# State-space stage: the rows of summed decays made by transposing each head's copied sums

## The chip, the cores and the metric

The kernel runs on one core of a Trainium2 chip. The metric is the device time of one execution in microseconds (us). Before the change it is 9991.08 us, the median of three runs (9980.09 to 9994.36).

## What is computed

The program is a four-layer model of 128 features and 2048 tokens, all in fp32. Only the mixer of the first layer matters here. It projects the tokens, passes `x` through a short convolution, and runs a linear recurrence in 16 heads of 16 channels with 64 states each:

```python
def _ssm_scan(x, dt, B_mat, C_mat, delta_param):
    delta = jax.nn.softplus(dt + delta_param[None, None, :])
    a_bar = jnp.exp(-delta * jnp.abs(dt))
    ...
    def step(h, inp):
        a_t, x_t, b_t, c_t = inp
        h = a_t[:, :, None, None] * h + x_t[..., None] * b_t[:, :, None, :]
        y_t = jnp.einsum('bhds,bhs->bhd', h, c_t)
        return (h, y_t)
    ...
```

The result is multiplied by a gate, divided by its root mean square and projected back. The other seven stages (expert layers, a memory, dense blocks, a quantized MLP, a second recurrence) are not touched.

## The kernel before

Every stage is written by hand: each engine (TensorE, VectorE, ScalarE, SyncE) has its own program, and semaphores order them. Each engine works its queue strictly as written. Nothing is planned by a tool.

`stage_ssm` handles the recurrence in chunks of 128 tokens, in a loop of 16 passes (`nc.Fori(0, NT)`, L387). A chunk is not run token by token: with `la` the logarithm of a token's decay in each head and `s` its running sum over the chunk, the decay from token j to token i is exp(s_i − s_j). A pass has two blocks, with a barrier after each, and a clearing barrier of all engines at its end.

The first block (L390 to L460) projects the chunk: L399 (`dt`), L400 (gate), L403 and L408 (B and C, transposed layout), L412 (B again, other layout), L415 (two transposes of `x`). VectorE computes `la` [128 tokens x 16 heads] at L449 and L451.

The second block (L464 to L602) is the one that changes. On TensorE, in the order of its queue:

- L481 multiplies `la` with `c.upto`, the triangle of ones: `p_col` [128 x 16], each token's running sum `s` for each head. VectorE copies it to `scol` (L546, semaphore `scol_read`).
- A loop over four groups `q` of four heads. Each has the **rows** (L488): for a head, `p_row[m, i] = s_i` in every partition m. They are made as a matmul of the head's column of `la`, broadcast over 128 columns, with `c.upto`. Then the **scores** (L496): B and C of the head, 64 states deep. From group 2 on the rows wait for `diff_done` of the group two before (its PSUM bank) and the scores for `mix_done`; behind the scores comes the **own part** (L477) of the group two before: four products of 16 columns.
- After the loop: the carried part (L503, 32 columns each), own parts 2 and 3, the state product (L510, 32 columns), two transposes of `y` (L517) and the output projection (L521).

VectorE waits for the rows of a group, takes the last column (`slast`, L551) and subtracts `scol` (L554, four times, into `dec`). ScalarE takes exp (L528). VectorE masks (L562) and multiplies with the scores (L565, `mix_done`). The order on VectorE is differences 0, 1, mix 0, differences 2, mix 1, differences 3, mix 2, mix 3.

A product of two fp32 operands is two instructions on TensorE, each with a weight load of its own; a transpose is one.

Of the kernel before, what the change touches and what calls it, by code (L numbers as in the profile page):

```python
# [10 lines left out]
P = 128  # L11
# [313 lines left out]
def head_at(q, r):  # L325

    return 8 * (q // 2) + 2 * r + q % 2
# [12 lines left out]
def stage_ssm(nc, c, x, h, xc, w_b, w_c, w_dt, w_gate, w_out, delta, gate):  # L340
# [6 lines left out]
    with Stage(nc, "ssm") as st:  # L347
# [9 lines left out]
        z, za, sp_in, sa, se, la, scol, slast, we, es, el = [  # L357
            st.sb(n, P, HEADS) for n in "z za sp_in sa se la scol slast we es el".split()]
# [7 lines left out]
        start = st.sem("start")  # L366
        with nc.Block() as block:
            @block.scalar
            def _(act):

                nc.scalar.preload_act_table_set("natural_log_exp_and_others")
# [7 lines left out]
        scol_done, srow_done, score_done, diff_done, dec_done, mix_done, scol_read, last_read = [  # L379
            st.sem(n) for n in "scol_done srow_done score_done diff_done dec_done mix_done scol_read last_read".split()]  # L380
# [6 lines left out]
        with nc.Fori(0, NT) as i:  # L387
# [76 lines left out]
            with ExitStack() as banks, nc.Block() as block:  # L464
                p_row, p_sc = [[banks.enter_context(nc.psum_tensor(f"ssm_ps_{n}{k}", [P, 4, P], F32))
                                for k in range(2)] for n in ("row", "sc")]
# [3 lines left out]
                @block.tensor  # L470
                def _(pe):
                    def own_part(q):

                        pe.wait_ge(mix_done, q + 1)
                        for r in range(4):
                            hd = head_at(q, r)
                            last = nc.tensor.matmul(p_y[:, hd * DH:(hd + 1) * DH], dec[:, 4 * q + r], xt[:, hd * DH:(hd + 1) * DH],  # L477
                                                    start=True, stop=True)
                        return last

                    nc.tensor.matmul(p_col[:, 0:HEADS], c.upto, la[:], start=True, stop=True).then_inc(scol_done, 1)  # L481
                    for q in range(4):

                        if q >= 2:
                            pe.wait_ge(diff_done, q - 1)
                        for r in range(4):
                            hd = head_at(q, r)
                            last = nc.tensor.matmul(p_row[q % 2][:, r], la[:, hd:hd + 1].broadcast_to([P, P]), c.upto,  # L488
                                                    start=True, stop=True)
                        last.then_inc(srow_done, 1)  # L490
                        if q >= 2:
                            pe.wait_ge(mix_done, q - 1)
                        for r in range(4):
                            hd = head_at(q, r)
                            rows = slice((hd % 2) * DS, (hd % 2 + 1) * DS)
                            last = nc.tensor.matmul(p_sc[q % 2][:, r], bt[rows, hd // 2], ct[rows, hd // 2],  # L496
                                                    start=True, stop=True)
                        last.then_inc(score_done, 1)
                        if q >= 2:
                            own_part(q - 2)  # L500
                    for pair in range(8):
                        cols = slice(pair * 2 * DH, (pair + 1) * 2 * DH)
                        last = nc.tensor.matmul(p_in[:, cols], ct[:, pair], state[:, cols], start=True, stop=True)  # L503
                    last.then_inc(inter_done, 1)
                    own_part(2)
                    own_part(3).then_inc(y_done, 1)
                    pe.wait_ge(xw_ready, 1)
                    for pair in range(8):
                        cols = slice(pair * 2 * DH, (pair + 1) * 2 * DH)
                        last = nc.tensor.matmul(p_st[:, cols], bk[:, pair * P:(pair + 1) * P], xw[:, cols],  # L510
                                                start=True, stop=True)
                    last.then_inc(state_done, 1)

                    pe.wait_ge(diff_done, 4)
                    pe.wait_ge(y_scaled, 1)
                    for k in range(2):
                        last = nc.tensor.transpose(p_row[0][:, k], y[:, k * P:(k + 1) * P], c.ident)  # L517
                    last.then_inc(turned, 1)
                    pe.wait_ge(turned_read, 1)
                    for k in range(2):  # L520
                        last = nc.tensor.matmul(p_row[1][:, 0], w_out[:, k], yt[:, k], start=(k == 0), stop=(k == 1))  # L521
                    last.then_inc(out_done, 1)
# [1776 lines left out]
```

## Time and profile before

| what | value |
|---|---|
| median of three runs | 9991.08 us |
| profiled execution, its own time | 9990.35 us |
| its span, first to last instruction | 9988.6 us |
| TensorE busy | 8463.7 us (85%) |
| VectorE busy | 7765.6 us (78%) |
| ScalarE busy | 5797.0 us (58%) |
| state-space loop, 16 passes | 91.1 to 674.2 us |
| mean granted clock of TensorE, whole span | 0.944 |

In the profile, PE is TensorE's matmul side and PEld its weight loads, DVE is VectorE, ACT ScalarE. "L488" is a line of the kernel. The granted clock is given as a share of full speed: 1.0 is 2.4 GHz, 0.5 is 1.2 GHz. Times are counted from the start of the span. An entry `ssm_ps_row<-top_constants,ssm_la` names what an instruction writes and reads. A few matmul records can be missing, and the ends of matmuls are modelled.

### The profile page before, as it was taken

The page shows a single profiled execution, that of the slowest core. Times are in us where ns is not written, and L with a number is a line of the kernel's source. Part 1 is how long each engine was busy: PE and PEld are TensorE (multiplying, and loading weights), DVE is VectorE, ACT ScalarE, POOL GpSimd, SP SyncE. Part 2 cuts the span into 40 slices and gives each one's busy share as a digit, 9 for nine tenths or more (in the row PEclk, how much of TensorE's full clock was granted, in tenths as well). Part 3 has the DMA queues.
Part 4 walks back from the last instruction along what each step waited for, and adds up shares of the span by engine and source line. Part 5 has one row for each costly group of instructions (what it writes and reads, how often), then busy time and mean ns, then how long its engine had stood idle before and what let it go on. Part 6 is the DMA issues. An engine that isn't in the chain of part 4 may idle for free. (4 is left out here: it accounts for less than half of the span.)

```text
span 9988.6 us, 146827 instructions
## 1 busy us (share of the span) xinstructions
PE 8463.7 (85%) x27582; PEld 4580.6 (46%) x27582; DVE 7765.6 (78%) x50227; ACT 5797.0 (58%) x36367; POOL 0.2 (0%) x4
## 2 busy tenths in 40 slices
PE   6879589825888888888888888888888888888886
PEld 5763344413444444444444444444444444444442
DVE  4543333367888888888888888888888888888884
ACT  2113144314666666667666667666667666666661
POOL 0000000000000000000000000000000000000000
PEclk8769699868999999999999999999999999999998
DMA  0000000000000000000000000000000000000000
GB/s 26 0 17 0 3 13 10 6 0 23 26 18 18 18 18 18 26 18 18 18 18 18 26 18 18 18 18 18 26 18 18 18 18 19 25 18 18 18 9 12
DMA packets 22072, 165.26 MB, mean 17 GB/s; under 512 B 5742, under 2 KB 10134, under 8 KB 12246
## 3 DMA queue, kind: packets, MB, share of 16 engines
q1 hardware_dynamic: 17803, 152.03, 3.9%
q14 instruction: 678, 5.55, 0.2%
q10 hardware_dynamic: 3403, 4.59, 0.1%
q8 instruction: 188, 3.08, 0.1%
HBM read 154.50 MB, written 2.11 MB: 16 GB/s over the span
## 5 line engine op out<-in xcount | busy, mean ns | idle before, releaser
L1869 PE MATMUL scan_carr<-top_constants 128*128 128x512 f32 x12288 | 5779.8, 606 | 0.0
L1869 PEld LDWEIGHTS scan_carr<-top_constants 128*128 128x128 f32 x12288 | 2179.2, 191 | 1959.7 <-issue 1959.7
L1865 PE MATMUL scan_carr<-scan_hist,top_constants 128*128 128x32 f32 x4096 | 836.8, 287 | 793.4 <-DVE scan_hist L2009 793.4
L1862 PEld LDWEIGHTS scan_carr<-top_constants 128*128 128x128 f32 x4096 | 778.4, 190 | 1048.8 <-issue 1048.8
L1865 PEld LDWEIGHTS scan_carr<-scan_hist,top_constants 128*128 128x128 f32 x4096 | 609.2, 188 | 1020.4 <-DVE scan_hist L2009 1020.4
L1910 ACT ACTIVATE scan_in_act<-scan_to_act 128x16 f32<-128x16 f32 x2048 | 344.1, 168 | 992.5 <-DVE scan_to_act L1978 992.5
L2009 DVE SCALAR_TENSOR_TENSOR scan_hist<-scan_rec,scan_ug 128x32 f32<-128x32 f32 x2048 | 394.2, 192 | 450.9 <-ACT scan_rec L1922 366.8
L1897 ACT ACTIVATE scan_to_dve<-scan_to_act 128x16 f32<-128x16 f32 x2048 | 344.1, 168 | 680.5 <-DVE scan_to_act L1963 680.5
L1862 PE MATMUL scan_carr<-top_constants 128*128 128x32 f32 x4096 | 623.6, 234 | 69.5 <-PEq L54 69.5
L1963 DVE TENSOR_TENSOR_SCAN scan_to_act<-scan_power 128x48 f32<-128x48 f32 x2048 | 546.0, 267 | 103.2
L1976 DVE TENSOR_TENSOR scan_pairs<-scan_to_dve,scan_units 128x32 f32<-128x32 f32 x4096 | 577.8, 183 | 0.0
L1793 DVE SCALAR_TENSOR_TENSOR scan_drive<-scan_rows,l3a_dtx,scan_eps 128x64 f32<-128x64 f32 x2048 | 517.4, 280 | 0.2 <-DMA scan_rows<-recurrence_rows 0.2
L1878 ACT ACTIVATE scan_t<-scan_rec 128x16 f32<-128x16 f32 x2048 | 442.2, 216 | 78.3 <-PEq L54 13.1
L1978 DVE TENSOR_TENSOR_SCAN scan_to_act<-scan_pairs 128x32 f32<-128x32 f32 x2048 | 477.3, 233 | 0.0
L1884 ACT ACTIVATE scan_csq<-scan_carr 128x32 f32<-128x32 f32 x2048 | 405.0, 198 | 120.1 <-PE scan_carr L1865 1.8
L1939 DVE TENSOR_TENSOR scan_v<-scan_hist,top_constants 128x32 f32<-128x32 f32 x2048 | 398.2, 194 | 78.9 <-PEq L54 2.9
L1985 DVE TENSOR_TENSOR scan_g<-scan_gu,scan_drive 128x32 f32<-128x32 f32 x2048 | 395.2, 193 | 71.7
L1943 DVE TENSOR_TENSOR scan_vm<-scan_v,scan_drive 128x64 f32<-128x64 f32 x2048 | 447.7, 219 | 0.0
L1942 DVE TENSOR_TENSOR scan_vsq<-scan_v 128x32 f32<-128x32 f32 x2048 | 392.9, 192 | 70.1 <-DVE scan_v L1939 0.2
L1981 DVE TENSOR_TENSOR_SCAN scan_to_act<-scan_pairs 128x32 f32<-128x32 f32 x2048 | 425.3, 208 | 0.0
L1966 DVE TENSOR_TENSOR scan_units<-scan_dots,scan_to_dve 128x64 f32<-128x64 f32 x2048 | 422.6, 206 | 0.0
L1880 ACT ACTIVATE scan_in_act<-scan_t 128x16 f32<-128x16 f32 x2048 | 383.9, 187 | 64.5
(628 smaller groups left out, 13951.4 us busy)
## 6 DMA issues: line engine op xcount, KB each, us to landing
scan_rows<-recurrence_rows SPq DMA_DIRECT2D x64, 2048.0 KB, 7.0
l_packed<-in_L_attn SPq DMA_DIRECT2D x8, 774.5 KB, 4.1
top_constants<-in_constants SPq DMA_DIRECT2D x1, 2239.0 KB, 11.2
l0f_w<-in_L_ffn_W SPq DMA_DIRECT2D x1, 2048.0 KB
l0f_w<-in_L_ffn_W ACTq DMA_DIRECT2D x1, 2048.0 KB
mod_w<-in_L_wmod SPq DMA_DIRECT2D x4, 384.0 KB, 4.8
l0a_w_in<-in_L_attn_W_in SPq DMA_DIRECT2D x1, 1160.0 KB, 5.4
top_x<-in_x ACTq DMA_DIRECT2D x1, 1024.0 KB, 10.2
```

Source lines behind the costliest of these rows:

```text
L1793: return nc.vector.scalar_tensor_tensor(out=drive[b][:, r].rearrange("p k n -> p (k n)"), in0=rows[b][:, r, 1:3].rearrange("p k n -> p (k ...
L1862: nc.tensor.matmul(carr[s % 2][:, 0:32], c.mean, c.eps32, start=True, stop=False)
L1865: nc.tensor.matmul(carr[s % 2][:, 0:32], c.mean, hist[b][:, r].rearrange("p c n -> p (c n)"), start=False, stop=True).then_inc(carrier, 1)
L1869: nc.tensor.matmul(carr[(s + 1) % 2][:], c.mean, c.square, start=True, stop=True)
L1878: nc.scalar.activation(t2[:], rec[:], ACT.Square, bias=-1.0).then_inc(t2_ready, 1)
L1884: nc.scalar.activation(flat(csq), carr[s % 2][:, 0:32], ACT.Square).then_inc(csq_ready, 1)
L1943: nc.vector.tensor_tensor(vm[:].rearrange("p k c n -> p k (c n)"), over(flat(v), 2), drive[b][:, r], ALU.mult).then_inc(vm_ready, 1)
L1963: nc.vector.tensor_tensor_scan(w, factor, summand, 0.0, ALU.mult, ALU.add).then_inc(w_ready, 1)
L1966: nc.vector.tensor_tensor(flat4(units), flat4(dots), over(rv, 4), ALU.mult).then_inc(units_ready, 1)
L1976: nc.vector.tensor_tensor(twice, over(mag, 2), over(units[:, k, 0], 2), ALU.add).then_inc(p_ready, 1)
L1978: nc.vector.tensor_tensor_scan(s_floor, pairs[:, 0, 0:32], pairs[:, 0, 32:64], 0.0, ALU.mult, ALU.add).then_inc(s_ready, 1)
L1981: nc.vector.tensor_tensor_scan(s_dir, pairs[:, 1, 0:32], pairs[:, 1, 32:64], 0.0, ALU.mult, ALU.add).then_inc(s_ready, 1)
```

## The change

TensorE first waits until VectorE has copied the sums (`scol_read`). Then each head's rows are a transpose of that head's column of `scol`, broadcast over 128 columns, instead of a matmul of its column of `la` with the triangle. The rest of the stage stays as it is.

```diff
                     nc.tensor.matmul(p_col[:, 0:HEADS], c.upto, la[:], start=True, stop=True).then_inc(scol_done, 1)
+                    pe.wait_ge(scol_read, 1)
                     for q in range(4):
 
                         if q >= 2:
                             pe.wait_ge(diff_done, q - 1)
                         for r in range(4):
                             hd = head_at(q, r)
-                            last = nc.tensor.matmul(p_row[q % 2][:, r], la[:, hd:hd + 1].broadcast_to([P, P]), c.upto,
-                                                    start=True, stop=True)
+                            last = nc.tensor.transpose(p_row[q % 2][:, r], scol[:, hd:hd + 1].broadcast_to([P, P]), c.ident)
                         last.then_inc(srow_done, 1)
```

## Rows read from the trace of the kernel before

**Rows 1.** Busy time by stage: start:end, length, busy us (instructions) by engine, clock, DMA

```profile
91.10:674.20 583.10, 488.50 (x2848) 437.65 (x2848) 316.17 (x895) 116.25 (x288) 0.00 (x0) 0.74 0.00 0
2252.00:9800.00 7548.00, 6634.45 (x20728) 3445.88 (x20728) 6691.29 (x47874) 5141.90 (x35236) 0.00 (x0) 0.99 0.05 19
```

**Rows 2.** Timeline, first pass: start, length, engine, line, instruction, [idle before <- releaser]

```profile
100.20 0.38 PE L415 MATMUL ssm_ps_x<-top_constants,ssm_xcc 128*128 128x128 f32 x2
101.73 0.37 PE L481 MATMUL ssm_ps_col<-ssm_la,top_constants 128*128 128x16 f32 x2 [1.14 <-PEq L390]
101.94 1.14 PE L488 MATMUL ssm_ps_row<-top_constants,ssm_la 128*128 128x128 f32 x8
102.13 0.17 DVE L546 COPY ssm_scol<-ssm_ps_col 128x16 f32<-128x16 f32 x1 [0.71 <-PE ssm_ps_col L481]
103.19 0.16 DVE L551 COPY ssm_slast<-ssm_ps_row 128x4 f32<-128x4 f32 x1 [0.88 <-PE ssm_ps_row L488]
...
105.29 0.16 DVE L551 COPY ssm_slast<-ssm_ps_row 128x4 f32<-128x4 f32 x1 [0.91 <-PE ssm_ps_row L488]
...
107.19 0.69 DVE L565 TENSOR_TENSOR ssm_dec<-ssm_dec,ssm_ps_sc 128x512 f32<-128x512 f32 x1
...
107.93 1.16 PE L496 MATMUL ssm_ps_sc<-ssm_ct,ssm_bt 64*128 64x128 f32 x8 [0.51 <-DVE ssm_dec L565]
...
109.93 1.14 PE L488 MATMUL ssm_ps_row<-top_constants,ssm_la 128*128 128x128 f32 x8
...
111.00 1.16 PE L496 MATMUL ssm_ps_sc<-ssm_ct,ssm_bt 64*128 64x128 f32 x8
...
118.40 3.60 PE L510 MATMUL ssm_ps_st<-ssm_xw,ssm_bk 128*128 128x32 f32 x16
```

**Rows 3.** Timeline of TensorE: the first matmul of five of the sixteen passes

```profile
128.50 0.61 PE L399 MATMUL ssm_ps_g<-l0a_w_in,ssm_hc 128*128 128x16 f32 x2 [4.28 <-DVE ssm_hc L437]
...
165.57 0.61 PE L399 MATMUL ssm_ps_g<-l0a_w_in,ssm_hc 128*128 128x16 f32 x2 [3.95 <-DVE ssm_hc L437]
...
199.52 0.61 PE L399 MATMUL ssm_ps_g<-l0a_w_in,ssm_hc 128*128 128x16 f32 x2 [3.93 <-DVE ssm_hc L437]
...
267.41 0.61 PE L399 MATMUL ssm_ps_g<-l0a_w_in,ssm_hc 128*128 128x16 f32 x2 [3.93 <-DVE ssm_hc L437]
...
307.43 0.61 PE L399 MATMUL ssm_ps_g<-l0a_w_in,ssm_hc 128*128 128x16 f32 x2 [3.94 <-DVE ssm_hc L437]
```

**Rows 4.** Busy time and clock after the fall in the first pass; around it in another

```profile
115.00:117.50 2.50, 2.50 (x13) 2.50 (x14) 1.26 (x5) 0.22 (x1) 0.00 (x0) 0.50 0.00 0
...
282.50:285.00 2.50, 2.00 (x17) 1.70 (x15) 2.40 (x8) 0.63 (x1) 0.00 (x0) 1.00 0.00 0
285.50:288.00 2.50, 2.50 (x12) 2.28 (x12) 0.90 (x5) 0.00 (x0) 0.00 (x0) 0.50 0.00 0
```

**Rows 5.** Timeline of TensorE in a pass of 40 us, around the fall

```profile
283.18 1.16 PE L496 MATMUL ssm_ps_sc<-ssm_ct,ssm_bt 64*128 64x128 f32 x8 [0.50 <-DVE ssm_dec L565]
284.26 1.07 PE L477 MATMUL ssm_ps_y<-ssm_xt,ssm_dec 128*128 128x16 f32 x8
285.18 2.01 PE L488 MATMUL ssm_ps_row<-top_constants,ssm_la 128*128 128x128 f32 x8
287.12 2.07 PE L496 MATMUL ssm_ps_sc<-ssm_ct,ssm_bt 64*128 64x128 f32 x8
```

**Rows 6.** Groups by line in the stage: count | busy us, mean ns | idle

```profile
L488 PEld LDWEIGHTS ssm_ps_row<-top_constants,ssm_la 128*128 128x128 f32 x512 | 64.2, 196 | 3.9
```

**Rows 7.** Instructions of line L415: ns min/median/max, first and last start

```profile
L415 PE MATMUL ssm_ps_x<-top_constants,ssm_xcc x32: 272/273/273, 100.2 to 649.8; 128*128 128x128 f32 x32
```

**Rows 8.** Sixteen transposes of a later stage: TensorE's timeline, then busy time and clock

```profile
2066.46 3.61 PE L1691 MATMUL fp_p_h<-top_constants,fp_hq 128*88 128x128 f32 x16 [24.66 <-PEq L1627]
...
2065.00:2070.00 5.00, 3.54 (x16) 3.00 (x16) 2.99 (x4) 0.00 (x0) 0.00 (x0) 0.50 0.00 0
2070.60:2070.80 0.20, 0.00 (x0) 0.00 (x0) 0.20 (x1) 0.00 (x0) 0.00 (x0) 1.00 0.00 0
```

## The prediction, made before the changed kernel was run

> **What bounds the kernel now.** I first read the stages [rows 1]. The scan from 2252 to 9800 us holds three quarters of the span and the change does not touch it. The state-space stage takes 583.1 us and keeps TensorE busy for 488.5 of them (84%), at a mean clock of 0.74 of full speed. So two things set this stage: TensorE's queue, and which of its two levels the clock has (1.0 is 2.4 GHz, 0.5 is 1.2 GHz).
>
> Then one pass of its loop (16 passes, 128 tokens each) in order of time [rows 2]. Who waits for whom, in the second block:
> - VectorE waits for the rows of sums at the first two groups of heads, 0.88 and 0.91 us; so it is free for the second from 105.29 − 0.91 = 104.38.
> - TensorE waits for VectorE once: 0.51 us ahead of the third group's scores at 107.93.
> - From 107.93 to the end of the state product at 122.0 (118.40 + 3.60) TensorE does not stop. The scores, own parts, rows, carried part and state product queue behind one another, and VectorE's last work hangs on their end.
>
> The matmuls that make the rows are therefore on the path for groups 0, 1 and 3. Those of group 2 are not, since TensorE waits after them anyway.
>
> Third, the length of a pass, between first matmuls of two passes [rows 3]. Three kinds exist: 199.52 − 165.57 = 33.95 us (six passes), 165.57 − 128.50 = 37.07 us (five of 37.0 to 37.4), and 307.43 − 267.41 = 40.02 us (four). The sixteenth has no successor. The work is the same in all. What differs is where the clock falls [rows 4]. In the first pass, and so in all short and middle ones, it falls late: it is 0.50 from 115.0 us on, 13 us after that pass's L481 at 101.73. In a long pass it is 1.00 until 285.0 and 0.50 from 285.5 on, close behind the third scores. In that long pass the fourth rows, the fourth scores, the carried part, three own parts and the state product run at 1.2 GHz [rows 5]: the last row group takes 287.12 − 285.18 = 1.94 us where it takes 111.00 − 109.93 = 1.07 us at 2.4 GHz [rows 2].
>
> **The change, part by part.**
>
> *Passes removed.* A group of rows is now 8 TensorE instructions, two for each fp32 matmul: 512 in 16 passes [rows 6], while a transpose is one instruction (32 at L415 for two in each of 16 passes [rows 7]). 256 of 512 go. A group costs 1.07 us now at full clock, 0.134 us an instruction. The price of a transpose has two ends. Below, the pair at L415: 0.38 us for both, 0.273 us for one, so 0.107 us apart [rows 2, 7]. Above, the 0.134 us of today, if the load of the new stationary column is what spaces them. I take 0.134, as all other 128-column work with a fresh stationary operand here has it. Four cost 0.54 us, a group saves 0.53 us (0.64 by the lower end). At half clock 16 transposes take 3.61 us [rows 8], (3.61 − 0.42) / 15 = 0.21 us each, 0.85 us a group against 1.94: 1.1 us saved.
>
> *Wait added.* TensorE waits for the copy of the sums (L546: 102.13 + 0.17 = 102.30). Queued behind it are all row groups and the scores, and VectorE waits for the first rows. TensorE has started within 0.05 us of a VectorE result (L565 ends 107.88, scores at 107.93 [rows 2]), so the first rows start at 102.35 where they start at 101.94: 0.41 us later. Ends of this cost: 0.37 us (no signal delay) and 0.6 us (if a load of 0.19 us comes first [rows 6]). No cover hides it, but four transposes end 0.53 us sooner, so group 0 nets −0.12 us.
>
> *Along the path, at an unchanged clock.* Group 0: −0.12 us. Group 1: another −0.53, so VectorE can take its rows at 105.29 − 0.65 = 104.64; VectorE is free from 104.38 [rows 2], so all of it counts. Sum −0.65 at the first mix, and the third scores start at 107.28. Group 2: nothing, TensorE's wait before those scores grows from 0.5 to 1.05 us. Group 3: −0.53 on a queue that doesn't stop, sum −1.2 us. Next late after that is VectorE, whose differences and mixes move forward by the same steps and whose 0.9 us of waiting at the second rows shrinks to 0.3; it still hides behind the queue. 16 × 1.2 = 19 us: 9990.35 − 19 = 9971 us (9967 by the lower end of a transpose). The copy that is transposed comes from the same matmul, no operation is added on VectorE, ScalarE or a DMA queue, and the two transposes at L517 keep their PSUM bank. Those have one answer: nothing.
>
> *The clock.* This is the part that decides. The four passes in which the clock fell early have the same look just before [rows 5]: TensorE had waited 0.50 us ahead of the third scores, and then ran the own part, eight instructions of 16 columns each, 0.9 us with little streaming. Only the row group and the scores (64 rows of the array) stream in that stretch. The change makes exactly this place thinner: the row group ahead of the wait has half its instructions, the wait doubles, and the row group behind it is halved as well. So I expect more passes to lose full speed there, some earlier still. Price: a long pass is 40.0 us, the other eleven average (6 × 33.95 + 5 × 37.1) / 11 = 35.4, so 4.6 us each. Both kinds lose 1.2 us by the sum above; in a long one the fall may come a group sooner, which puts one group of scores (2.07 us at half clock [rows 5] for 1.16 [rows 2]) at the slower level, about +1 us. So 34.2 us for a pass that keeps its clock, 39.8 us for a long one. With n long passes the sixteen take 547 + 5.6 n against 4 × 40.0 + 12 × 35.4 = 585 now. The present mix (n = 4) is near the sum without the clock; at n = 7 the change gains nothing; all sixteen is +52 us.
>
> I take n = 9: between the four of now and all, nearer the middle because the place that decides has lost a half of two of its streaming groups but not the scores. 547 + 50 = 597, +12.6 us: 9990.35 + 12.6 = 10003 us. The median of the runs shown is 9991.1, 0.7 us above the profiled execution, so it stands for both.
>
> A rule that speaks against the change has to be weighed. Do transposes count as work for the clock? [rows 8] say yes: after 24.7 us of idle TensorE nothing but 16 transposes ran (2066.46 to 2070.07), the clock was 0.50 until 2070.0 and 1.00 at 2070.6, where TensorE runs nothing. The same happens at all four such groups of that stage. The Trainium skill, "TensorE: Matmul & The Clock Gate", Part 4, states that the full clock does not engage for transpose mode because it does not count as busy in the same way. By that rule the row groups would be worth nothing to the clock and every pass would be a long one (the rival below). The trace disagrees at this place, so of the rival's 0.18 below only 0.03 are for it.
>
> **Rivals.**
> - *The clock stays as it is* (n = 4 or fewer). For it: full speed is also kept through idle TensorE from 100.6 to 101.7 [rows 2]. Against it: four passes already fall at the place that is thinned. Time: 9971 us, with 9967 as its low end.
> - *Every pass becomes long.* Place: the stretch between the second and the fourth row group; price 5.6 us a pass; from n = 11 it is slower by more than the 20 us that count. All sixteen: +52 us, 10042; with falls already at the second scores, another 1.2 us a pass, 10061. For it: two of three streaming groups there are halved. Against it: twelve of sixteen passes cross that place at full speed today and may have something to spare. This is the same time that the page's rule on transpose mode would give.
> - *The transpose doesn't do what it says*: a column broadcast with stride zero as stationary operand is issued as two instructions. Then only the wait stays, +0.41 us a pass, 16 × 0.41 = 7 us: 9997. Against it: the 32 instructions at L415 say one for one [rows 7].
>
> **How the numbers follow.** 0.2% of the time is 20 us, about what a measurement here can tell from no change. Chances: 5 to 10 long passes 0.42 (9980 to 10009, likeliest 10003); clock as before 0.15 (9971, on the border: 0.11 faster, 0.04 same); 11 to 15 long passes 0.22 (10014 to 10036); all long 0.18 (10042 to 10061); broken transpose 0.03. Faster 0.11, same 0.04 + 0.42 + 0.03 = 0.49, slower 0.22 + 0.18 = 0.40. The range runs from 9968 to 10050: below it lies only a part of the second case, above it half of the all-long one. The likeliest case alone is 9980 to 10009.
>
> **What the changed profile would show.** The rows' line as 256 instructions of 0.27 us, four to a group, 0.11 to 0.13 us apart. First transposes 0.6 us after L481, not 0.2. VectorE's wait at the first rows near 0.8 us, at the second near 0.3, at the fourth near 0.2. TensorE's wait before the third scores near 1 us. The scan's 7548 us unchanged. Passes of about 34 and 40 us with more of the latter; and the stage's mean clock under 0.74. It is wrong if the stage's clock stays at 0.74 or rises (then the first rival), if no pass is under 36 us (then the second), or if some other stage moves by more than a few us.

## The result: slower by 0.6%, and the profile after

The changed kernel takes 10051.55 us (four runs, 10044.73 to 10055.56) beside 9989.79 us (four runs, 9980.09 to 9994.36) of the kernel before: ratio 1.0062, 95% interval 1.0045 to 1.0080. The forecast was 10003, range 9968 to 10050. The profiled execution took 10050.1 us, its span 10048.3; before it was 9988.6, so 59.7 us have to be found. One execution below, of the run "first group by matmul", was in a slow state (10929.73 us at a mean clock of 0.721): its median of ten, 10008.74 us, is 10008.36 without it, and its ratio leaves it out. The added wait is line L482, the rows' line is L489 instead of L488, and all other lines named keep their numbers.

Stages first, as in [rows 1]. The state-space loop now runs from 89.8 to 736.2 us, and the scan is the same stretch moved by 59.7 us:

```profile
89.80:736.20 646.40, 550.54 (x2592) 486.18 (x2592) 318.25 (x895) 116.28 (x288) 0.00 (x0) 0.61 0.00 0
2311.70:9859.70 7548.00, 6634.57 (x20728) 3445.88 (x20728) 6691.33 (x47874) 5141.84 (x35236) 0.00 (x0) 0.99 0.05 19
```

The scan runs as it did, with the same instructions in the same 7548 us. The state-space loop takes 63.3 us more (646.4 against 583.1); what stands ahead of it and between it and the scan takes 1.3 and 2.3 us less. The loop runs 256 TensorE instructions fewer and still keeps TensorE busy for 62.0 us more, at a mean clock of 0.61 instead of 0.74. VectorE's and ScalarE's busy times there are within 2.1 us of what they were. The loss is TensorE's clock. The first matmuls of passes two to five, as in [rows 3]:

```profile
131.99 0.61 PE L399 MATMUL ssm_ps_g<-l0a_w_in,ssm_hc 128*128 128x16 f32 x2 [4.28 <-DVE ssm_hc L437]
173.78 0.61 PE L399 MATMUL ssm_ps_g<-l0a_w_in,ssm_hc 128*128 128x16 f32 x2 [3.95 <-DVE ssm_hc L437]
215.54 0.61 PE L399 MATMUL ssm_ps_g<-l0a_w_in,ssm_hc 128*128 128x16 f32 x2 [3.93 <-DVE ssm_hc L437]
253.50 0.61 PE L399 MATMUL ssm_ps_g<-l0a_w_in,ssm_hc 128*128 128x16 f32 x2 [3.93 <-DVE ssm_hc L437]
```

So passes of 41.8 us (173.78 − 131.99) and of 38.0 us (253.50 − 215.54). Of the fifteen that have a successor ten take 41.8 to 42.2 and five 37.9 to 38.0. None takes the 34 us of before. From the first to the sixteenth first matmul it is 608.0 us, where it was 549.4: 58.6 of the 63.3 us. The rest is the last pass.

Where the clock falls shows in the first pass. The timeline, as in [rows 2]:

```profile
100.28 0.37 PE L481 MATMUL ssm_ps_col<-ssm_la,top_constants 128*128 128x16 f32 x2 [1.14 <-PEq L390]
100.69 0.17 DVE L546 COPY ssm_scol<-ssm_ps_col 128x16 f32<-128x16 f32 x1 [0.70 <-PE ssm_ps_col L481]
100.92 0.65 PE L489 MATMUL ssm_ps_row<-top_constants,ssm_scol 128*128 128x128 f32 x4 [0.27 <-DVE ssm_scol L546]
101.50 1.16 PE L496 MATMUL ssm_ps_sc<-ssm_ct,ssm_bt 64*128 64x128 f32 x8
101.67 0.16 DVE L551 COPY ssm_slast<-ssm_ps_row 128x4 f32<-128x4 f32 x1 [0.81 <-PE ssm_ps_row L489]
...
102.58 1.02 PE L489 MATMUL ssm_ps_row<-top_constants,ssm_scol 128*128 128x128 f32 x4
103.53 2.07 PE L496 MATMUL ssm_ps_sc<-ssm_ct,ssm_bt 64*128 64x128 f32 x8
...
110.31 1.09 PE L489 MATMUL ssm_ps_row<-top_constants,ssm_scol 128*128 128x128 f32 x4
111.33 2.07 PE L496 MATMUL ssm_ps_sc<-ssm_ct,ssm_bt 64*128 64x128 f32 x8
...
121.89 3.60 PE L510 MATMUL ssm_ps_st<-ssm_xw,ssm_bk 128*128 128x32 f32 x16
```

And busy time and clock by window, as in [rows 4]:

```profile
101.00:102.00 1.00, 1.00 (x8) 0.83 (x9) 0.33 (x2) 0.00 (x0) 0.00 (x0) 1.00 0.03 8
103.00:105.50 2.50, 2.50 (x11) 1.98 (x9) 1.79 (x6) 1.16 (x2) 0.00 (x0) 0.50 0.00 0
```

The first scores run at 2.4 GHz (1.16 us), the second at 1.2 GHz (2.07 us). The fall comes 2.4 us behind L481. In the kernel before it came 13 us behind it in this pass. Over the sixteen passes it comes 1.4 to 2.7 us behind L481 in eleven and 7.8 to 8.1 us behind it in five. I call these **place 1** and **place 2**. Before, no pass fell at place 1 and four fell near place 2. TensorE idles 1.14 us ahead of L481 in both kernels. New right behind that are the wait (0.27 us of idle shown, first rows 0.64 us after L481 instead of 0.21) and a row group of 0.65 us instead of 1.14.

The rows' line, instruction by instruction:

```profile
L489 PE MATMUL ssm_ps_row<-top_constants,ssm_scol x256: 272/412/473, 100.9 to 718.9; 128*128 128x128 f32 x128
  DVE ssm_scol L546: 10.1, 32
```

256 instructions, 272 ns at full clock. The median of 412 ns says that most of them ran at half clock. The second line is the added wait: its 32 entries, 10.1 us in all, are 16 of TensorE's matmul side and 16 of its weight loads.

### The profile page after: what moved, and what is told of

The parts are those of the page before. It is cut to its first block and busy times, and to the rows that moved or that the text cites. A ratio compares the mean times of both kernels' runs of the same rounds, so it can differ in the third digit from the quotient of the medians.

```text
span 10048.3 us, 146315 instructions
## 1 busy us (share of the span) xinstructions
PE 8522.9 (85%) x27326; PEld 4628.1 (46%) x27326; DVE 7767.6 (77%) x50227; ACT 5796.9 (58%) x36367; POOL 0.2 (0%) x4
```

## Experiments

Of what changed three things could lose the clock: the wait (TensorE idles longer), the halved row groups (less streaming), and the transposes as a kind of instruction. The expectations call these theories C, A and B. A part of the edit alone, doubled or replaced tells them apart. "Passes" are the fifteen distances between first matmuls at L399 of the profiled execution. "Falls" are counted from that pass's sum of decays (L481, in some of these kernels a few lines on). The kernel before took 9974.58 us beside the first four experiments, 9974.82 beside the next four, and 9979.86 beside the last four; each ratio is taken against the kernel before that ran beside it.

**The wait alone.** Rows by matmul, as before; only the wait is added.

```diff
+                    pe.wait_ge(scol_read, 1)
                     for q in range(4):
```

> The rows are matmuls with the triangle as before; only TensorE's wait for the copied sums is added. Theory A (the clock falls earlier because half of the instructions that stream through TensorE are gone, whatever they are): the wait alone costs its 0.4 us a pass, +7 us, about 9997 us (9985 to 10015), clock falls mostly after 12 us behind L481. Theory B (transposes do not count for the clock): the same as A. Theory C (the added idle time of the wait is what loses the clock): most passes above 40 us, about 10050 us.

10053.15 us, ratio 1.0074 (1.0057 to 1.0091): as slow as the whole change, as theory C had it. The timeline of TensorE in its second pass, then busy time and clock around the fall:

```profile
139.23 0.37 PE L481 MATMUL ssm_ps_col<-ssm_la,top_constants 128*128 128x16 f32 x2 [1.15 <-PEq L390]
139.86 1.16 PE L489 MATMUL ssm_ps_row<-top_constants,ssm_la 128*128 128x128 f32 x8 [0.27 <-DVE ssm_scol L547]
140.95 1.42 PE L497 MATMUL ssm_ps_sc<-ssm_ct,ssm_bt 64*128 64x128 f32 x8
```

```profile
140.00:141.00 1.00, 1.00 (x9) 0.88 (x9) 0.00 (x0) 0.00 (x0) 0.00 (x0) 1.00 0.00 0
...
142.00:143.00 1.00, 1.00 (x5) 0.78 (x5) 0.32 (x2) 0.63 (x1) 0.00 (x0) 0.50 0.00 0
```

The wait moves the first rows to 0.63 us behind L481. The clock is gone 2.5 us behind it, with full row groups of eight matmul instructions. Nine of sixteen passes fall at place 1 (those with a successor take 45.6 us); the other seven keep the clock to +14.6 and beyond and take 34.8 to 35.1. So the wait alone makes place 1, and costs far more than 16 × 0.41 = 7 us. None falls at place 2: that one needs something else.

**Every transpose twice.** The change, with a wasted second copy of each transpose, so that a row group has eight instructions again.

```diff
                         for r in range(4):
                             hd = head_at(q, r)
-                            last = nc.tensor.transpose(p_row[q % 2][:, r], ...)
+                            for _ in range(2):
+                                last = nc.tensor.transpose(p_row[q % 2][:, r], ...)
```

> The changed kernel with every row transpose issued twice into the same place, so a group streams 8 instructions again, as before, but all of them transposes. Theory A: the clock holds as before the change, passes of 34 to 40 us, about 9997 us (9985 to 10020). Theory B: nothing of the clock comes back and each group takes 0.5 us (full clock) to 0.85 us longer, so 10060 to 10090 us. Theory C: like B, the wait is still there.

10015.71 us (10012.40 to 10042.09), ratio 1.0038 (1.0024 to 1.0052). This is a time that theory A named, but early falls stay, which theory A did not have. The profiled execution is the longest of the five; the first matmuls of its second, third and fourth pass:

```profile
137.17 0.61 PE L399 MATMUL ssm_ps_g<-l0a_w_in,ssm_hc 128*128 128x16 f32 x2 [4.28 <-DVE ssm_hc L437]
182.35 0.61 PE L399 MATMUL ssm_ps_g<-l0a_w_in,ssm_hc 128*128 128x16 f32 x2 [3.95 <-DVE ssm_hc L437]
216.74 0.61 PE L399 MATMUL ssm_ps_g<-l0a_w_in,ssm_hc 128*128 128x16 f32 x2 [3.93 <-DVE ssm_hc L437]
```

Two kinds, 45.2 and 34.4 us: the picture of the wait alone. Eight falls lie at place 1 (+1.8 to +2.6), eight at +14.6 or later, none at place 2. Doubled transposes hold the clock across place 2 just as matmuls do. So at place 2 the kind of instruction is not what loses it. That the median is 37 us under that of the wait alone while the profile is near it fits a count of early falls that differs between executions (10.8 us each); the other executions have no trace, so this stays an inference.

**Plain matmuls in the gap.** The change, with two fp32 matmuls of constants (four instructions) in each row group.

```diff
                             last = nc.tensor.transpose(p_row[q % 2][:, r], ...)
+                            if r % 2:
+                                last = nc.tensor.matmul(p_col[:, P:2 * P], c.ident, c.upto, start=True, stop=True)
```

> The changed kernel with two plain fp32 matmuls of 128 columns (constants, into an unused part of the bank of the column sums) added to the four transposes of each group: 4 transposes and 4 matmul instructions. Theory A: as before the change, about 9997 us (9985 to 10020). Theory B: half of the streaming that counted is back, so between, 10020 to 10060 us. Theory C: about 10060 us.

10035.48 us (10017.36 to 10047.74), ratio 1.0056 (1.0037 to 1.0075). Same picture: 45.2 and 34.4 us, falls at place 1 or from +14.6 on. Filling behind the wait removes place 2, but not place 1. The time lies where theory B had it (10020 to 10060). The passes don't bear theory B out: with four transposes and four matmul instructions in a group they are those of eight transposes in a group.

**Halved row groups, no wait, no transpose.** The kernel before, with rows for two heads of a group instead of four. The decays and last sums of the other two heads are taken from these, and `we` is the exponential of zero: that part of the computation is left out.

```diff
-                        for r in range(4):
+                        for r in range(2):
                             hd = head_at(q, r)
                             last = nc.tensor.matmul(p_row[q % 2][:, r], la[:, hd:hd + 1].broadcast_to([P, P]), c.upto, ...)
```

> The kernel of before, no wait and no transpose, but with rows made for two heads of each group only (4 instructions instead of 8); the other two heads use their rows, the last column is one head's for all four, and the weights of the state update are exp(0): the decays are partly left out, all VectorE and ScalarE instructions stay. Theory A: the clock falls as in the changed kernel, most passes above 40 us, 10035 to 10055 us. Theory B: no transposes, so the clock loses less: 9985 to 10025 us. Theory C: no wait, so only the shorter groups: about 9971 us.

10013.63 us, ratio 1.0038 (1.0025 to 1.0050), though half the rows are missing. That is a miss for theory A (10035 to 10055) and for theory C (about 9971); it lies in theory B's range (9985 to 10025), but no row of this kernel is a transpose. Its fourth pass around the fall (timeline of TensorE, then busy time and clock):

```profile
226.17 0.37 PE L481 MATMUL ssm_ps_col<-ssm_la,top_constants 128*128 128x16 f32 x2 [1.15 <-PEq L390]
226.38 0.69 PE L488 MATMUL ssm_ps_row<-top_constants,ssm_la 128*128 128x128 f32 x4
...
231.48 1.16 PE L496 MATMUL ssm_ps_sc<-ssm_ct,ssm_bt 64*128 64x128 f32 x8 [0.95 <-DVE ssm_dec L565]
232.56 1.06 PE L477 MATMUL ssm_ps_y<-ssm_xt,ssm_dec 128*128 128x16 f32 x8
```

```profile
232.00:234.00 2.00, 2.00 (x18) 1.86 (x16) 1.82 (x5) 0.63 (x1) 0.00 (x0) 1.00 0.00 0
...
236.00:238.00 2.00, 2.00 (x11) 2.00 (x11) 1.79 (x3) 0.28 (x3) 0.00 (x0) 0.50 0.00 0
```

Place 2 without a transpose in the row groups and without the wait: falls at +8.3 to +8.5 in twelve passes, at +1.6 to +2.4 in four. TensorE's idle ahead of the third scores has grown from 0.51 to 0.95 us, and the row groups are half as long; which of these two loses the clock at place 2 is not separated. The four at place 1 say that a halved first group can lose the clock there without the wait, though less often than the wait (nine passes). So either part of the change, alone, loses the clock.

**First group by matmul.** The change, but group 0 keeps its matmuls (and so needs no copied sums), and the wait moves ahead of group 1, where the copy is long done.

```diff
-                    pe.wait_ge(scol_read, 1)
                     for q in range(4):
+                        if q == 1:
+                            pe.wait_ge(scol_read, 1)
...
+                            if q == 0:
+                                last = nc.tensor.matmul(p_row[q % 2][:, r], la[:, hd:hd + 1].broadcast_to([P, P]), c.upto, ...)
+                            else:
+                                last = nc.tensor.transpose(p_row[q % 2][:, r], ...)
```

> The change without its wait at the first group: group 0 gets its rows by matmul as before, groups 1 to 3 by transposes, and the wait for the copied sums stands ahead of group 1, when the copy has long been made. Theory now, of two places: the wait loses the clock 1.4 to 2.7 us behind L481 (it did so in 9 of 16 passes of the run that adds the wait alone, at 45.6 us a pass against 34.8), and halved rows lose it near +8 us (37.5 to 38 us a pass). So here no fall, or at most 3, ahead of +3 us, nearly all at +8 us, 16 passes of 37.0 to 37.9 us: 20 to 35 us faster than the changed kernel, 0 to 1.004 of the kernel before. Rival: any transposes lose the clock early, then it stays at the changed kernel's time, 1.006.

10008.74 us, ratio 1.0026 (1.0016 to 1.0036). Place 1 is empty: no fall ahead of +5.9. Thirteen falls lie between +5.9 and +8.8, the other three at +12.7. This run takes the wait from its place and gives group 0 its eight instructions back, both at once. Place 2 stays, as expected. What I had not expected is a **place 3**, in three passes at +5.9 to +6.0 (41.1 us each), where TensorE waits for the first mix ahead of the third scores. In the fifth pass:

```profile
258.06 1.79 PE L501 MATMUL ssm_ps_sc<-ssm_ct,ssm_bt 64*128 64x128 f32 x8 [1.01 <-DVE ssm_dec L570]
```

**Two places filled.** The change, with a wasted matmul of 512 columns of constants (a filler) where TensorE idles ahead of L481, and the own part of group 0 given 96 moving columns, those that stream through TensorE, instead of 16 (what lies beyond the head's own is overwritten by the head it belongs to).

```diff
+                    pe.wait_ge(sp_a, 1)
+                    nc.tensor.matmul(p_g[:], c.ident, c.square, start=True, stop=True)
...
-                            last = nc.tensor.matmul(p_y[:, hd * DH:(hd + 1) * DH], dec[:, 4 * q + r], xt[:, hd * DH:(hd + 1) * DH],
+                            end = min(hd * DH + (96 if q % 2 == 0 and q in (0,) else DH), HEADS * DH)
+                            last = nc.tensor.matmul(p_y[:, hd * DH:end], dec[:, 4 * q + r], xt[:, hd * DH:end],
```

> The changed kernel with more streaming at the two places alone: one fp32 matmul of 512 columns of constants behind the last transposes of the first block, while VectorE still works there, and the first own part of the loop (L477, group 0) with 96 columns instead of 16, of which the later ones overwrite what is too much. Two-place theory: no falls ahead of +3 us and none near +8 us, so falls near +12 to +15 us as in the short passes, passes of 33 to 36 us, ratio 0.992 to 0.999. Rival (the clock falls for another reason, the wait's stall or the transposes themselves): passes of 38 and 42 us stay, ratio 1.005 to 1.01.

9990.35 us, ratio 1.0014 (1.0004 to 1.0024), a miss: I had expected 0.992 to 0.999. No fall at place 1, with the wait where the change has it, and only two at +7.8. Five of the sixteen fell at place 3, which I had not reckoned with.

**Wide operands on the kernel before.** No filler and no change of the rows. Own parts 0 and 2, the carried part and the state product get up to 96 moving columns instead of 16 and 32. The cut shows the carried part; the others are widened in the same way.

```diff
+                        cols = slice(pair * 2 * DH, min(pair * 2 * DH + 96, HEADS * DH))
                         last = nc.tensor.matmul(p_in[:, cols], ct[:, pair], state[:, cols], start=True, stop=True)
```

> The kernel before with wider moving operands where the clock falls late: own parts of groups 0 and 2, carried part and state product stream up to 96 columns instead of 16 or 32 (what is too much is overwritten by the next). 
9926.39 us (9925.56 to 9938.75), ratio 0.9950 (0.9934 to 0.9967), as expected. Timeline of TensorE in its first pass:

```profile
108.59 1.13 PE L478 MATMUL ssm_ps_y<-ssm_xt,ssm_dec 128*128 128x96 f32 x8
...
111.66 1.06 PE L478 MATMUL ssm_ps_y<-ssm_xt,ssm_dec 128*128 128x16 f32 x8
112.58 1.95 PE L505 MATMUL ssm_ps_in<-ssm_state,ssm_ct 128*128 128x96 f32 x16
...
116.15 1.95 PE L513 MATMUL ssm_ps_st<-ssm_xw,ssm_bk 128*128 128x96 f32 x16
```

Eight instructions of 96 columns take 1.13 us and eight of 16 columns 1.06: six times the columns for 7%. The clock now holds to +19.0 and later in every pass, and the state product takes 1.95 us instead of the 3.60 of [rows 2]. All passes take 32.2 to 34.0 us.

**The same on the changed kernel**, with the filler ahead of the sum of decays.

> The changed kernel with both: the filler matmul at the end of the first block and the wide operands of own parts 0 and 2, carried part and state product. Theory: with the clock held everywhere the change gives its 1.2 us a pass (19 us) on top of the wide kernel before: passes of 30.5 to 32.5 us, ratio 0.986 to 0.993, and 0.001 to 0.002 below the wide kernel before. Rival: the wait or the transposes lose the clock still: ratio above 0.998.

9979.40 us, ratio 1.0002 (0.9992 to 1.0012), a miss: it lies where the rival was, by which the wait or the transposes still lose the clock. Seven passes take 31.5 to 32.9 us, where the kernel before with wide operands takes 32.2 to 34.0, but six take 41.1 and two 38.0. Its third pass around the fall, the timeline and then busy time and clock:

```profile
169.35 0.65 PE L492 MATMUL ssm_ps_row<-top_constants,ssm_scol 128*128 128x128 f32 x4
171.01 1.71 PE L499 MATMUL ssm_ps_sc<-ssm_ct,ssm_bt 64*128 64x128 f32 x8 [1.01 <-DVE ssm_dec L570]
172.65 2.02 PE L480 MATMUL ssm_ps_y<-ssm_xt,ssm_dec 128*128 128x96 f32 x8
```

```profile
169.00:170.00 1.00, 1.00 (x8) 0.64 (x7) 1.00 (x4) 0.40 (x1) 0.00 (x0) 1.00 0.00 0
170.00:172.00 2.00, 0.99 (x7) 0.99 (x7) 1.90 (x8) 0.23 (x1) 0.00 (x0) 0.86 0.00 0
172.00:173.00 1.00, 1.00 (x6) 0.78 (x4) 0.90 (x3) 0.63 (x1) 0.00 (x0) 0.50 0.00 0
```

The fall follows the 1.01 us of idle, 6 us behind the sum of decays.

**All three places filled.** The same, with a matmul of 384 columns in that idle stretch.

```diff
+                        if q == 2:
+                            nc.tensor.matmul(p_col[:, P:4 * P], c.ident, c.square[:, 0:3 * P], start=True, stop=True)
                         if q >= 2:
                             pe.wait_ge(mix_done, q - 1)
```

> The changed kernel with the wide moving operands and the filler behind the gates' matmul, as in the run of wide operands on the changed kernel, and with one more filler (384 columns) where TensorE waits for the first mix ahead of the third scores, in an idle stretch of 1.01 us there. My theory (the clock is lost at separate places of a pass, and the third place is this idle stretch): no fall ahead of +18 us behind L481's counterpart, every pass 31.5 to 33 us, none of 38 or 41; 9905 to 9915 us beside 9974.8 of the kernel before (ratio 0.993 to 0.994), so 10 to 20 us under the wide operands on the kernel before. Rival (what loses the clock near +6 us is the transposes themselves, wherever TensorE idles): falls at +6 us stay in some passes, which take 38 to 41 us as before, and the time is near 9979 us.

9911.69 us (9906.81 to 9915.22), ratio 0.9932 (0.9918 to 0.9945), the time that my theory of separate places had. The transposes are all still there, so they are not what loses the clock at place 3. Timelines of TensorE and VectorE, first pass:

```profile
101.19 0.37 PE L484 MATMUL ssm_ps_col<-ssm_la,top_constants 128*128 128x16 f32 x2 [0.30 <-PEq L390]
101.83 0.65 PE L492 MATMUL ssm_ps_row<-top_constants,ssm_scol 128*128 128x128 f32 x4 [0.27 <-DVE ssm_scol L553]
102.59 0.16 DVE L558 COPY ssm_slast<-ssm_ps_row 128x4 f32<-128x4 f32 x1 [0.81 <-PE ssm_ps_row L492]
104.18 0.16 DVE L558 COPY ssm_slast<-ssm_ps_row 128x4 f32<-128x4 f32 x1 [0.40 <-PE ssm_ps_row L492]
105.65 0.81 PE L495 MATMUL ssm_ps_col<-top_constants 128*128 128x384 f32 x2
106.82 1.16 PE L501 MATMUL ssm_ps_sc<-ssm_ct,ssm_bt 64*128 64x128 f32 x8 [0.36 <-DVE ssm_dec L572]
109.40 1.16 PE L501 MATMUL ssm_ps_sc<-ssm_ct,ssm_bt 64*128 64x128 f32 x8
109.51 0.16 DVE L558 COPY ssm_slast<-ssm_ps_row 128x4 f32<-128x4 f32 x1 [0.25 <-PE ssm_ps_row L492]
```

No pass falls ahead of +16.2, and all fifteen take 31.2 to 33.5 us, 483.1 us together. That misses a little of what I had said: no fall ahead of +18 and no pass above 33 us; three passes fell at +16.2 to +16.3 and take 33.5 us.

**The kernel before, held in the same way** (wide operands and the filler ahead of the sum of decays, so that the clock stays full to +19.0 or later in every pass; "held" means this), as a base:

> The kernel before with wide operands and the filler behind the gates' matmul, no wait, rows by matmul: the base to which the runs of the wait and of the change with the clock held are to be compared. The filler lies in 1.15 us in which TensorE idles and ends before the sum of decays can start, so 9920 to 9930 us, as without it (9926.4).

9929.61 us (9920.25 to 9932.22), ratio 0.9950 (0.9936 to 0.9964). The filler adds nothing to the wide operands.

**The wait alone, held in the same way:**

> The kernel before with the wait alone (rows by matmul, as in the run of the wait alone), with wide operands and the filler behind the gates' matmul. If the wait costs only its own time once the clock is held, a pass is 0.41 us over that of the same kernel without the wait, 6 to 7 us in all, and no pass is over 35 us. If the wait is dear in itself, it costs more than 10 us here too.

9938.98 us (9935.22 to 9948.71), ratio 0.9960 (0.9947 to 0.9974). Its first and sixteenth first matmul, and then those of the base:

```profile
90.71 0.61 PE L399 MATMUL ssm_ps_g<-l0a_w_in,ssm_hc 128*128 128x16 f32 x2 [19.36 <-DVE ssm_hc L439]
...
602.63 0.61 PE L399 MATMUL ssm_ps_g<-l0a_w_in,ssm_hc 128*128 128x16 f32 x2 [3.95 <-DVE ssm_hc L439]
```

```profile
90.81 0.61 PE L399 MATMUL ssm_ps_g<-l0a_w_in,ssm_hc 128*128 128x16 f32 x2 [19.36 <-DVE ssm_hc L439]
...
589.39 0.61 PE L399 MATMUL ssm_ps_g<-l0a_w_in,ssm_hc 128*128 128x16 f32 x2 [3.95 <-DVE ssm_hc L439]
```

511.9 against 498.6 us over fifteen passes: 0.89 us a pass in the profiled executions, of which that with the wait is the longest of its five. By the medians it is 9.4 us in all, 0.59 us a pass. That is the price of the wait with the clock held, where it is 79 us without. It is more than the 6 to 7 us that I expected. The passes of the base take 32.3 to 34.1 us and those with the wait 34.1 (the first 34.45). In the base the clock comes back 4.2 to 5.9 us ahead of the sum of decays, with the wait always 4.3 to 4.5 us ahead of it. So part of the price may be the clock again, at the start of a pass; how much was not separated.

**First group by matmul, held in the same way:**

> As the run with three places filled, but group 0's rows by matmul and the wait for the copied sums ahead of group 1. By the prediction's sum group 0 nets only 0.12 us from its transposes, so this is within 3 us of that run (9905 to 9918 us). A rival (the transposes of group 0 gain their 0.53 us because VectorE's copy overlaps something else) would have it 5 us or more slower than that run.

9911.16 us (9906.22 to 9915.32), ratio 0.9932: 0.5 us from the run with transposes in all groups, less than the executions of either differ. Group 0 gains nothing that can be told by its transposes, where 0.12 us a pass was worked out.

## Why the prediction was wrong

**Right: what bounds the stage.** TensorE's queue and the level of its clock. The change halves the rows' instructions and the stage gets 63 us longer, with the other engines as busy as before.

**Right: the price of rows by transposes.** 256 instructions of 0.272 us at full clock, first group 0.65 us for four, so (0.65 − 0.272) / 3 = 0.126 us apart; 0.134 was taken, between 0.107 and 0.134. At half clock it was priced too low: the fourth group starts at 110.31 and the scores behind it at 111.33, 1.02 us; 0.85 was worked out.

**Right: the wait's own length.** First rows 0.64 us behind L481 instead of 0.21, so 0.43 us later; 0.41 was said.

**Right: the sum along the path at an unchanged clock.** With the clock held, the third scores start 106.82 − 101.19 = 5.63 us behind the sum of decays, against 107.93 − 101.73 = 6.20 [rows 2]: −0.57, said −0.65. The fourth scores: 8.21 against 9.27, −1.06, said −1.2. In the held kernel before the two are 6.20 and 9.26, so the wide operands don't make this difference. By the medians the held change is 9929.61 − 9911.69 = 17.9 us faster than the held kernel before; 19 was said. A part of this, too, may be the clock at the start of a pass. VectorE's waits at the first, second and fourth rows are 0.81, 0.40 and 0.25 us; 0.8, 0.3 and 0.2 were said. TensorE's wait ahead of the third scores is 1.01 us without a filler; "near 1".

**Wrong: the step of the wait, "No cover hides it, but four transposes end 0.53 us sooner, so group 0 nets −0.12 us".** On the path that is near enough so. The step left out what the wait does to the clock, a term that the prediction put at nothing. The wait lies 0.4 us behind a stretch in which TensorE idles 1.14 us already, and behind it the wait alone loses the clock in nine of sixteen passes and costs 10053.15 − 9974.58 = 79 us. The prediction had looked at this stretch and counted it in favour of the first rival, since full speed was kept across it. That it was kept said nothing of how much was to spare. With the filler in the 1.14 us no pass falls there, though the wait stays (two places filled); with the wait moved behind matmuls that need nothing (first group by matmul) none does either. The halved first group has a share as well, four passes when it is alone; how the eleven of the changed kernel divide between the two is open.

**Wrong by its size: the term of the clock, "547 + 5.6 n" with n = 9.** It gave +12.6 us; 10051.55 − 9989.79 = +61.8 us was measured. The place that the prediction named is real: halving the rows alone makes twelve passes fall at +8.3 to +8.5, and five of the changed kernel's fall at +7.8 to +8.1. But these take 38.0 us, less than the 39.8 worked out; the eleven that fall at place 1 take 41.8, which is 2 us more, since the second and third groups run at half speed too. And no pass was left over: n was 16, as the 0.18 rival "every pass becomes long" had it, whose 10042 to 10061 (the upper end for falls already at the second scores) holds the measured 10051.55. That this rival holds the time is in part luck: it named the stretch between the second and the fourth row group, where five of the sixteen falls lie; the other eleven lie ahead of it or in its first 0.4 us, behind the wait. By passes that were measured: ten of 41.8 and five of 38.0 are 608 us; the forecast's mix would have been 597 × 15 / 16 = 560. The term is to be read as a count over several places, each with a price of its own.

**Right: the weighing of the rule on transposes.** Doubled transposes hold the clock where groups of eight matmul instructions hold it (no fall at place 2 in either), the wait alone loses it with no transpose in a row group, and halved matmuls lose it at place 2. So the long passes are not there because transposes do not count. The Trainium skill, "TensorE: Matmul & The Clock Gate", Part 4, states that transpose mode does not engage the full clock; in this kernel's runs the kind of instruction made no difference.

Of the signs named beforehand one showed: the second rival was to hold if no pass is under 36 us, and none is. The shortest takes 37.9 us. The stage's mean clock of 0.61 is under 0.74, as said, and the scan is unchanged.

## What to carry to other kernels

When TensorE sits near the point where it loses its clock, price an edit twice: once along the path, and once by what it does to each idle or thinly streaming stretch, also where the clock is kept today, since a 0.4 us wait behind 1.1 us of idle, in a loop of 16 passes, cost 79 us here. Look for the clock's reserve before trimming matmul work: giving matmuls of 16 and 32 columns up to 96 moving columns cost 7% of a group's time (1.13 us for 1.06) and gained 0.5% of the whole, and only with the clock held did the transposes give their 18 us. The wide operands alone beat both kernels. The fastest is the change with wide operands and both fillers, whether the first group's rows are transposes or matmuls: 9911 us, ratio 0.9932 (0.9918 to 0.9945).

## What the runs showed of the hardware that was not expected

- Less work took longer: with half of the rows not computed and no wait the kernel is slower than before (ratio 1.0038).
- Falls come in a few stretches of a pass, not spread over it: +1.4 to +2.7, +5.9 to +6.1, +7.8 to +8.8, +11.5 to +15.1 and from +16 on, in all fourteen kernels.
- Identical passes of one execution alternate between two lengths. In the changed kernel which one it is goes with how far ahead of L481 the clock had risen: in the five passes that got across place 1 it was 5.5 to 5.9 us, in the eleven others 4.2 to 5.5 us. So the wait and the halved group decide together with where the clock rose in that pass. Why the clock rises at another distance in each pass is open.
- A matmul of 384 columns of constants in an idle stretch takes 0.81 us and delays nothing: the scores behind it still wait 0.36 us for VectorE.
